# Layer 0 MoE: where the first batch's value projection for layer 1 is made, and in which PSUM bank

### What is the reference?

```python
# layer 0 MoE (8 experts, top 2), x: (128 tokens, 256) a sequence
for e in range(8):
    y += cw[:, e] * ((silu(h @ w1[e]) * (h @ w2[e])) @ w3[e])
x = x + y
# layer 1 attention
k = layernorm((ctx @ Wk + bk) per head);  v = ctx @ Wv + bv
kv_dca = ctx[-16:] @ Wkv_dca + bkv_dca
x = x + (attn(q, k, v) + attn(q, k_dca, v_dca)) @ Wo + bo
```

### What does the change do?

The value projection of batch 0 is issued ahead of the down product of unit 0, in `psY[3]` (whose second half is free, and whose first half held the keys of batch 1) and no longer in `psGU[0]` after unit 5. The projection of batch 1 stays where it was, in `psGU[1]`. ScalarE copies the values of batch 0 in the iteration `u` = 2, behind the silu of unit 4, and those of batch 1 where it copied both. TensorE waits for that copy before unit 3, whose down product writes `psY[3]`. The projections are three matmuls in the program, each of which stands in the trace as two.

```diff
@@ -2361,7 +2361,7 @@
-        vbanks = psGU[0:B] if kn else psY[2:2 + B]
+        vbanks = [psY[3], psGU[1]] if kn else psY[2:2 + B]
@@ -2506,13 +2506,17 @@
                     if early_kv and u == 2 // EX:
 
                         pe.wait_ge(following.s_kc if kn else following.s_vc, B)
+                    if kn and u == 0:
+                        pe.wait_ge(following.s_kc, B)
+                        following.pe_V(pe, vbanks[0], 0)
+                    if kn and u == 3:
+                        pe.wait_ge(following.s_vc, 1)
                     if shared and u == 0:
                         c.pe_keep_clock(psY[3][:].rearrange("p b d -> p (b d)"), 8)
                     down(u)
                     if kn and u == U - 3:
-                        for b in range(B):
-                            pe.wait_ge(s_h, U - GU + b + 1)
-                            following.pe_V(pe, vbanks[b], b)
+                        pe.wait_ge(s_h, U - GU + 2)
+                        following.pe_V(pe, vbanks[1], 1)
@@ -2803,6 +2807,8 @@
                             silu_one(u + LOOK, ch)
                         if ch == 0:
                             high_next()
+                        if kn and u == 2:
+                            following.act_V(act, vbanks[0], 0)
                         if kn and u == 4:
                             kn.act_squares(act)
@@ -2811,8 +2817,7 @@
                 if kn:
                     kn.act_rstd(act)
-                    for b in range(B):
-                        following.act_V(act, vbanks[b], b)
+                    following.act_V(act, vbanks[1], 1)
```

### What does the profiler show before the change?

One profiled execution on the slowest core, in us unless ns is written; L12 is line 12 of the kernel. 1 busy time (PEld: TensorE's weight loads), 2 busy tenths in 40 slices (PEclk: granted clock), 3 DMA queues, 4 the chain that ended last, 5 costly groups with the idle time before them and its releaser, 6 DMA issues. The chain is left out here.

```text
span 346.9 us, 7092 instructions; the slowest of 8 cores (343.7 to 346.9 us)
## 1 busy us (share of the span) xinstructions
PE 309.9 (89%) x2488; PEld 246.8 (71%) x2506; DVE 259.9 (75%) x568; ACT 176.3 (51%) x390; POOL 174.1 (50%) x177
## 2 busy tenths in 40 slices
PE   6898799989979988989898989789989899899994
PEld 2576699986778746749798888546655566479994
DVE  3668788894699589975499995666688767469986
ACT  1565677652463658627766534125452355445631
POOL 1199805280453569111434975489824750166850
PEclk9899999999999999999999999999999999999999
DMA  7868601563000093015154000380000000360000
GB/s 175 251 183 250 155 12 47 227 176 105 2 2 1 1 281 143 3 58 217 39 220 154 1 2 0 105 306 2 3 3 0 2 2 2 102 251 13 1 2 30
DMA packets 12094, 30.60 MB, mean 88 GB/s; under 512 B 4118, under 2 KB 7963, under 8 KB 10140
## 3 DMA queue, kind: packets, MB, share of 16 engines
q1 hardware_dynamic: 12060, 30.16, 27.4%
HBM read 29.89 MB, written 0.26 MB: 87 GB/s over the span
## 5 line engine op out<-in xcount | busy, mean ns | idle before, releaser
L129 DVE TENSOR_TENSOR moe_wl<-moe_raw,moe_wh 128x768 fp32r<-128x768 f32 x39 | 42.9, 1105 | 8.0 <-ACT moe_wh L121 8.0
L121 ACT CAST moe_wh<-moe_raw 128x768 fp32r<-128x768 f32 x47 | 39.1, 839 | 6.4 <-PE L1moe_psY L2474 6.4
L2398 POOL TENSOR_TENSOR L1moe_hl<-L1moe_hf,L1moe_hh 128x256 fp32r<-128x256 f32 (+1 forms) x24 | 20.2, 842 | 30.8 <-ACT L1moe_hh L2777 30.3
L1528 ACT ACTIVATE L_pT<-L_psE 128x1024 f32<-128x1024 f32 x20 | 20.5, 1024 | 27.6 <-PE L_psE L1492 27.6
L1507 DVE TENSOR_REDUCE L_mxp<-L_psS 128x8 f32<-128x1024 f32 (+2 forms) x24 | 24.7, 1040 | 6.1 <-PE L_psS L1483 5.9
L547 POOL TENSOR_TENSOR moe_wl<-moe_raw,moe_wh 128x1024 fp32r<-128x1024 f32 x9 | 21.5, 2387 | 10.7 <-ACT moe_wh L537 10.0
L2458 PE MATMUL L1moe_psGU<-L1in_xh,moe_wh 128*128 128x256 f32 (+1 forms) x96 | 20.0, 290 | 4.2 <-issue 2.7
L537 POOL CAST moe_wh<-moe_raw 128x1024 fp32r<-128x1024 f32 x9 | 11.7, 1311 | 19.7 <-PE l_psY L704 19.7
L129 POOL TENSOR_TENSOR moe_wl<-moe_raw,moe_wh 128x768 fp32r<-128x768 f32 x10 | 18.5, 1847 | 2.8 <-DVE L3moe_hl L2398 2.5
L2458 PE MATMUL L1moe_psGU<-L1in_xh,moe_wl 128*128 128x256 f32 (+1 forms) x96 | 19.1, 280 | 0.0
L2458 PE MATMUL L1moe_psGU<-L1in_xl,moe_wh 128*128 128x256 f32 (+1 forms) x96 | 18.9, 280 | 0.0
(11 more groups left out here) (485 smaller groups left out, 1045.4 us busy)
## 6 DMA issues: line engine op xcount, KB each, us to landing
moe_raw<-in_L_pack SPq DMA_DIRECT2D x15, 1152.0 KB, 8.1
moe_raw<-in_L_attn SPq DMA_DIRECT2D x12, 512.0 KB, 6.9
moe_raw<-in_L_pack SPq DMA_DIRECT2D x2, 768.0 KB, 5.6
x<-in_x SPq DMA_DIRECT2D x1, 256.0 KB, 3.4
w_L1q<-in_L_xattn_Wq SPq DMA_DIRECT2D x1, 256.0 KB
w_L1d<-in_L_xattn_Wkv_dca SPq DMA_DIRECT2D x1, 256.0 KB
w_L1o<-in_L_xattn_Wo SPq DMA_DIRECT2D x1, 256.0 KB
w_L2q<-in_L_xattn_Wq SPq DMA_DIRECT2D x1, 256.0 KB
```

The costliest lines, as they stand in the source:

```text
L121: copy(self.c.wh[:, s], self.c.raw[:, s]).then_inc(self.s_hi, 1)
L129: ops.tensor_tensor(self.c.wl[:, s], self.c.raw[:, s], self.c.wh[:, s].bitcast(F32), ALU.subtract).then_inc(self.s_lo, 1)
L1528: nc.scalar.activation(pT[m % 2][:], psE[:], ACT.Exp, scale=SCALE).then_inc(s_ex, 1)
L2398: ops.tensor_tensor(hl[u % SETS][ch][0:rows, :], hf[m % NB][0:rows, :], hh[u % SETS][ch][0:rows, :].bitcast(F32), ALU.subtract).then_inc(s ...
```

### What were the times without the change?

| | us |
|---|---|
| time, median of 3 runs (lowest, highest) | 346.76 (346.71, 346.82) |
| span of the profiled execution, core 4, the slowest (the cores: 343.7 to 346.9) | 346.9 |
| TensorE busy in the span | 309.9 (89%) |
| TensorE, VectorE, ScalarE, GpSimd busy in 94 to 100 of the span | 4.64, 5.27, 3.73, 2.76 of 6.00 |
| the same in 106 to 112 | 5.88, 5.86, 2.52, 2.23 of 6.00 |
| the same in 112 to 114.8 | 2.80, 1.43, 2.07, 1.64 of 2.80 |
| VectorE, low half of unit 0's hidden values (L2398), start and duration | 97.55, 0.42 |
| ScalarE idle ahead of unit 5's silu, which starts at 105.74 | 2.10 |
| TensorE idle ahead of unit 2's down product | 0.42 |
| ScalarE, its table load at the end of the loop (L2811), start and duration | 113.10, 1.28 |
| ScalarE, its four value activations (L1047), start and duration | 114.88, 1.55 |
| VectorE, the last two additions to x (L2578), start and duration | 117.58, 0.88 |
| layer 1's first matmul (L1392), start | 118.94 |

### What happened to the run time?

Change in run time: -0.66%.

The changed kernel took 345.25 us (median of 14 runs) where the kernel before, timed beside it, took 347.56 us (14 runs): a ratio of 0.9934, with a 95% interval of 0.9913 to 0.9955. That is 0.66% faster, and of 347.56 us the interval is 1.6 to 3.0 us.

What follows compares the result with a forecast made beforehand. TensorE's gapless stream from unit 5's down product was taken to bound the stage's end. 346.76 - 1.58 + 0.06 = 345.24, with a little lost at the stage's end 345.3 us, between 344.9 and 346.0.

Steps and rivals of the forecast that it cites:

- TensorE's late stream sets the end of the stage: From unit 5's down product to the stage's end, TensorE's stream lasts longest, running without a gap.
- The early place costs 0.06 us, and that is absorbed: Before unit 0's down product: projection fills 1.36 us idle, ends 0.06 us late (at most 0.3); later idle places absorb most.
- The size of the gain, 1.58 us: Late stretch after unit 5: without batch 0's projection, unit 7's down product could start 1.58 us sooner, 114.89 instead of 116.47.
- A little lost at the stage's end, to GpSimd: Stage's end: GpSimd's key norm stays at 116.53 and could take back some tenths if its semaphore clearing is slow.
- The way to a slower kernel, two more table loads around the early copy: ScalarE before unit 5's silu: two 1.28 us loads make silu over 1.6 us late, time 347.1 us; slower: chance 0.03.

Runs made afterwards that it cites:

- the changed kernel's later run: The changed kernel unaltered, timed again beside the kernel before: on cores 4 to 7 a median span of 342.35 us against 344.05, stages of 23.43 to 23.45 us.

### Why was the prediction right, and which term was mis-sized?

**The main cause.** The stage is the end of layer 0's mixture, counted on each core from the start of batch 1's key projection to layer 1's first matmul. In it each expert is one unit, and the down product is the last of the unit's matrix products. The change takes a 1.68 us projection out of the late place, behind unit 5's down product, where TensorE's stream has no gap and ends last. It puts it ahead of unit 0's down product, where TensorE stood idle for 1.36 us in any case. The stage fell from 25.13 to 23.45 us. With the projection made early and once more in the late place, it was 25.13 us again, and the time was 0.9999 of that of the kernel before (0.9977 to 1.0022).

**TensorE's late stream sets the end of the stage: right.** It was forecast from a timeline with no idle time between unit 5's down product and the stage's end. With two more activations put behind ScalarE's table load, ScalarE ended 0.75 us later and the stage stayed at 23.46 us. With TensorE's late projection put back alone, the stage grew by 1.68 us.

**The early place costs 0.06 us, and that is absorbed: right.** Unit 0's down product starts 4.68 us after batch 1's key projection instead of 4.62. The forecast looked for idle time to absorb this ahead of unit 2's down product, but it is gone one unit sooner: unit 1's down product starts after 7.12 us in both kernels, since it waits for VectorE's low half (the low-order part of the hidden values). Batch 1's late projection then starts 17.04 to 17.07 us after the key projection in both (on all cores but core 4 of before, which one slow VectorE operation delays). An early place as such is not free: one unit later, the same projection cost 0.95 us of the stage (24.40 against 23.45). The idle places ahead of the down products of units 1 and 2 took up only 0.3 and 0.5 us of its 1.58. It also moved the GpSimd operation that makes unit 3's low half under a VectorE one, which made it 0.48 us longer and held TensorE for 0.20 us.

The Trainium skill, "TensorE: Matmul & The Clock Gate", in its table of specifications, says that TensorE may pull weight loads ahead of running matmuls, and in "The mechanism" that the matmuls start and end strictly in the order of the program. The traces agree on the starts: with the projection one unit further back in the program, its inputs and its bank ready, TensorE again stood idle for 1.36 us ahead of unit 0's down product, and the idle time was filled only when the program had the projection there.

**The size of the gain, 1.58 us: the term that was mis-sized, by 0.10.** I read it as the distance between the starts of the two late projections (112.44 - 110.86 on core 4). That is what the first of them takes, and what the one that is left takes after the change (112.20 - 110.62 on core 6). The second one took more: on core 6 of before it starts at 111.97 and unit 6's down product at 113.65, 1.68 us, and the stage became shorter by this. The timelines of TensorE and of its weight loads (PEld) on that core, before the change, show the step:

```profile
110.39 0.60 PE L2155 MATMUL L0moe_psGU<-w_L1v,context 128*128 128x256 f32 x2
110.82 0.59 PE L2156 MATMUL L0moe_psGU<-w_L1d,context 128*128 128x256 f32 x2
111.34 0.69 PE L2157 MATMUL L0moe_psGU<-w_L1bkv,sel_seg 2*128 2x256 f32 x2
111.97 0.70 PE L2155 MATMUL L0moe_psGU<-w_L1v,context 128*128 128x256 f32 x2
112.50 0.59 PE L2156 MATMUL L0moe_psGU<-w_L1d,context 128*128 128x256 f32 x2
```

```profile
110.27 0.31 PEld L2155 LDWEIGHTS L0moe_psGU<-w_L1v,context 128*128 128x128 f32 x2
...
111.34 0.29 PEld L2157 LDWEIGHTS L0moe_psGU<-w_L1bkv,sel_seg 2*128 2x128 f32 x2 [0.33 <-issue]
111.97 0.30 PEld L2155 LDWEIGHTS L0moe_psGU<-w_L1v,context 128*128 128x128 f32 x2 [0.33 <-DVE L0moe_hf L2564]
```

The pair of L2155 that follows the matmuls with 2 rows of weights takes 0.53 us of the stream, and the first pair, which follows full ones, 0.43. The first pair's weight load starts at 110.27, 0.12 us ahead of its matmul and under the one before it. The second pair's starts at 111.97, together with its matmul and 0.06 us before the modelled end of the 2-row matmuls (111.34 + 0.69), after 0.33 us of idling. The load ahead of unit 6's down product does the same at 113.65. In the late place two such steps stood behind each other, and the change took one of them out with the projection.

**A little lost at the stage's end, to GpSimd: wrong, by under 0.1 us.** The forecast read on core 4 that GpSimd's key norm ends 23.08 us after the key projection (116.53 - 93.45), and that it stays there while TensorE comes sooner. But core 4 was 0.57 us late there, from one slow VectorE operation (below). On core 6 the norm ends after 22.51 us before the change and after 22.50 with it, and TensorE's last matmul after 23.12 with it. So it is 0.6 us ahead, and nothing was lost in the stage; of the 1.68 us, 0.03 are lost by the start of layer 3's mixture of experts.

**The way to a slower kernel, two more table loads around the early copy: did not happen.** The copy ran at 103.68 for 0.84 us with no load beside it, and ScalarE idled 1.35 us before the next silu. The price set on this way was also too high: two loads of 1.28 us and the copy's 0.84 are 3.40 us against 2.10 us of idling, so that the silu would have been 1.3 us late and not over 1.6. Added to the 345.3 us forecast, that is an estimate of 346.6 us and not 347.1. The Trainium skill, "ScalarE: Activation LUTs", in "Table sets: the hidden batching unit", says that a copy is in every table set; the trace agrees.

**The total.** 345.3 us was forecast and 345.25 measured; that they lie so near is luck. The forecast began at 346.76 us, the median of three runs. Beside the changed kernel the kernel before took 347.56 us (14 runs), since the slowest core's time varies from run to run. The gain that belongs to the change is 1.65 to 1.7 us, 0.2 us above the 1.46 us between the forecast's start and its end.

### What carries over to other kernels?

Work that depends on nothing recent belongs in the program where its engine waits in order, even far from where its result is used, if a bank is free until the copy. Look for an idle place of about its size, since one unit further on the same work cost 0.95 us. Read what a removal is worth from the start of the removed work to the start of what follows it, not from the time of a similar piece beside it. And when a change touches one stage, measure that stage on every core: here it was the same within 0.05 us on eight cores, while the slowest core's time moved by over 2 us from run to run.

### What did the runs show of the hardware that I had not expected?

**An idle spell in the first 10 us goes with the slowest cores.** In the trace of before, the core that ends last is late before the stage begins: core 4 reaches batch 1's key projection at 93.45 and core 3 at 90.57, 2.88 us of the 3.2 us between their spans. The windows of core 4 before the change (busy time of PE, PEld, DVE, ACT and POOL with counts, then granted clock, DMA share, GB/s):

```profile
6.00:8.00 2.00, 1.06 (x5) 0.29 (x3) 0.74 (x2) 0.00 (x0) 0.38 (x1) 1.00 1.02 280
8.00:10.00 2.00, 0.18 (x1) 0.18 (x2) 0.00 (x0) 0.40 (x1) 0.00 (x0) 0.80 0.90 289
10.00:12.00 2.00, 2.00 (x7) 1.11 (x8) 1.33 (x2) 1.82 (x4) 0.00 (x0) 0.50 0.93 273
12.00:14.00 2.00, 2.00 (x9) 1.05 (x8) 1.93 (x5) 0.52 (x1) 0.00 (x0) 0.85 0.83 285
```

and of core 3 of the same run:

```profile
8.00:10.00 2.00, 2.00 (x12) 1.16 (x13) 1.30 (x2) 1.22 (x3) 0.00 (x0) 1.00 1.00 376
10.00:12.00 2.00, 1.82 (x8) 0.82 (x7) 1.93 (x5) 1.18 (x2) 0.00 (x0) 1.00 1.04 273
```

Core 4's TensorE is nearly idle in 8 to 10 us, while the DMA engines are busy, and then works at a granted clock of 0.50, that is 1.2 GHz, from 10 to 12; core 3 keeps 1.00, 2.4 GHz. Core 6 of the same run (0.40 us busy of 2.00 in 8 to 10, then 0.50) and core 6 after the change (0.34 us, then 0.50) show the same, so it is in both kernels. It is not the only thing that makes a core late: core 0 of before has no such spell and reaches the key projection at 92.56. Why TensorE waits there on some cores and not on others was not tried.

**GpSimd and VectorE wait for each other on SBUF.** With the projection one unit later, GpSimd's low half took 1.22 us instead of 0.74 when it began inside VectorE's two-input subtraction, which itself kept its 0.95 us. The Trainium skill, "SBUF — State Buffer", in "Who interferes with whom", says that a VectorE instruction with two SBUF inputs contends with a GpSimd instruction that reads SBUF, since its second input comes through the read interface they share. The trace agrees: of the 0.62 us that the two overlapped by, GpSimd lost 0.48.

It goes the other way too, in every kernel of this case. The timelines of VectorE and then of GpSimd on core 4 before the change:

```profile
102.02 1.18 DVE L2398 TENSOR_TENSOR L0moe_hl<-L0moe_hf,L0moe_hh 128x256 fp32r<-128x256 f32 x1
...
103.72 0.76 DVE L2643 TENSOR_TENSOR L0moe_cw<-L0moe_tmp,L0moe_col 128x16 f32<-128x16 f32 x1
```

```profile
100.91 2.00 POOL L2201 TENSOR_TENSOR w_L1q<-w_L1q,w_means 128x512 f32<-128x512 f32 x1
103.72 0.73 POOL L2398 TENSOR_TENSOR L0moe_hl<-L0moe_hf,L0moe_hh 128x256 fp32r<-128x256 f32 x1 [0.80 <-ACT L0moe_hh L2777]
```

VectorE's low half of unit 2 began inside GpSimd's operation and took 1.18 us, where unit 0's took 0.42 with GpSimd idle. Unit 2's down product waits for it (102.02 + 1.18 = 103.20, start 103.34), so the idle time ahead of that down product comes at least in part from this.

**One small VectorE operation sometimes takes 0.58 us more, where it meets a GpSimd one.** The division that makes the gate weights (L2643 above, 128x16 elements) took 0.76 us on core 4 of before and on one core of the changed kernel's later run, and 0.17 or 0.18 on all other cores of all runs. In all kernels but the one with the projection a unit later it starts within 0.02 us of GpSimd's low half of unit 3. On the two slow cores GpSimd's operation kept its 0.73 us, and VectorE's ended 0.03 to 0.04 us behind it; on the others VectorE's was short, and GpSimd's took 0.76 to 0.79. On core 6 of before, where the stage was 25.14 us and not 25.49:

```profile
103.61 0.18 DVE L2643 TENSOR_TENSOR L0moe_cw<-L0moe_tmp,L0moe_col 128x16 f32<-128x16 f32 x1
```

Which of the two comes first would thus decide 0.36 us of the stage. This is read from the traces; no run moved one of the two operations to try it.
